# Loading the first end batches of expert rows after the tiles that hold tokens

## What was changed

VectorE counts the tiles that hold tokens: with U of them (`SURE` plus the last of `I2F`), it works out how many lie in even and in odd positions, times 16, the increment of one DMA on its semaphore. SyncE reads the two numbers and waits for so many scatters on each semaphore, then loads the first four batches, and only behind these loads waits for all 113 scatters. The rest of the end stage is as it was.

```diff
+        tiles_of = k.take(2, parts=1, dt=I32)
+        tilef = k.take(2, parts=1)
...
+            sp.wait_ge(pads_zeroed, 32)
+            sp.wait_ge(tiles_counted, 1)
+            stored = [sp.value_load(tiles_of[0:1, b:b + 1], min_val=16, max_val=(SLOT_TILES + 1) // 2 * 16) for b in range(2)]
+            for b in range(2):
+                sp.wait_ge(yo_stored[b], stored[b])
+            for n in range(DEEP):
+                load_y(n)
             sp.wait_ge(yo_stored[0], (SLOT_TILES - SLOT_TILES // 2) * 16)
             sp.wait_ge(yo_stored[1], SLOT_TILES // 2 * 16)
-            sp.wait_ge(pads_zeroed, 32)
-            for n in range(DEEP):
-                load_y(n)
...
+            def used_tiles():
+                op(dve.tensor_scalar(tilef[:, 1:2], I2F[0:1, NX - 1:NX], 0.5, 0.5 * SURE - 0.25, ALU.mult, ALU.add))
+                op(dve.tensor_scalar(tilef[:, 1:2], tilef[:, 1:2], ROUND, None, ALU.add))
+                op(dve.tensor_scalar(tilef[:, 1:2], tilef[:, 1:2], ROUND, None, ALU.subtract))
+                op(dve.scalar_tensor_tensor(out=tilef[:, 0:1], in0=I2F[0:1, NX - 1:NX], scalar=float(SURE), in1=tilef[:, 1:2], op0=ALU.add, op1=ALU.subtract))
+                op(dve.tensor_scalar(tiles_of, tilef, 16.0, None, ALU.mult))
+                dve.sem_inc(tiles_counted, 1)
...
+                elif i == 28:
+                    used_tiles()
```

More of the change, by code:

```diff
@@ L387, in gnn_moe_kernel @@
         f_x2, f_step, f_read, f_var, f_sd, f_stat, f_norm, f_scaled, f_z, f_out = (sem(f"final_{n}") for n in ("x2", "step", "y_read", "var", "sd", "stat", "norm", "scaled", "residual", "out"))
-        pads_zeroed = sem("pads_zeroed")
+        pads_zeroed, tiles_counted = sem("pads_zeroed"), sem("used_tiles_counted")
         out_stored = [sem(f"out_stored{i}") for i in range(2)]
```

## The computation

```python
x = x + gnn(layernorm(x), edge_attr, u, W1, b1, W2, b2, src, dst)     # 100000 edges
# mixture of experts: 16 experts, 2 chosen for each row
x2 = layernorm(x)
topk_vals, topk_idx = top_k(x2 @ gate_w + gate_b, 2)
w = softmax(topk_vals)
expert_out = relu(x2 @ w1[e] + b1[e]) @ w2[e] + b2[e]                 # 256 -> 512 -> 256
y = x2 + sum over the two chosen experts of w * expert_out
out = x + layernorm(y) * gamma + beta
```

## The kernel as it stood

| what | before |
|---|---|
| time, median of 3 | 1329.76 us |
| the profiled execution: its own time | 1334.45 us |
| the profiled execution: its span | 1332.7 us |
| TensorE busy | 1185.9 us (89%) |
| VectorE busy | 788.0 us (59%) |
| granted clock of TensorE, mean | 0.909 |
| granted clock, 1200 to 1220 us | 1.00 |
| granted clock, 1230 to 1332 us | 0.50 |

### Profiler output for the unedited kernel

One profiled execution on the slowest core, in us unless ns is written; L12 is line 12 of the kernel. 1 busy time (PEld: TensorE's weight loads), 2 busy tenths in 40 slices (PEclk: granted clock), 3 DMA queues, 4 the chain that ended last, 5 costly groups with the idle time before them and its releaser, 6 DMA issues.

```text
span 1332.7 us, 28448 instructions
## 1 busy us (share of the span) xinstructions
PE 1185.9 (89%) x6684; PEld 1003.7 (75%) x6685; DVE 788.0 (59%) x3039; ACT 646.1 (48%) x1969; POOL 773.3 (58%) x1061
## 2 busy tenths in 40 slices
PE   2003999999999999999999989999999999999798
PEld 1003888888888888878888888899999999997343
DVE  4999999899799899903534014542222222222886
ACT  5963556655665665655664332223333333333554
POOL 4876666666666667666754235556666666663222
PEclk7555999999999999989999989999999999998555
DMA  9986677768758775592110348856666666664763
GB/s 313 287 269 232 201 275 284 283 237 318 256 215 294 276 239 189 218 334 80 47 45 28 115 155 296 269 174 205 212 212 204 211 212 211 210 212 123 244 203 93
DMA packets 131029, 282.67 MB, mean 212 GB/s; under 512 B 25609, under 2 KB 38283, under 8 KB 130821
## 3 DMA queue, kind: packets, MB, share of 16 engines
q1 hardware_dynamic: 93937, 218.40, 48.3%
q0 software_dynamic: 26048, 43.47, 10.4%
q10 hardware_dynamic: 10964, 19.96, 4.4%
HBM read 167.27 MB, written 114.25 MB: 211 GB/s over the span
## 4 chain that ended last, share of the span: by engine, by line
PE 63%; DMA 10%; issue 9%; POOL 8%; ACT 7%; POOLq 2%; DVE 1%; ACTq 1%; SPq 0%; DVEq 0%
PE ps L1158 14%; PE ps L1166 13%; PE ps L1048 8%; PE ps L1034 7%; PE ps L1036 7%; DMA mem<-piece_carry,mem 4%; PE ps L1199 3%; PE ps L1201 3%; POOL mem L571 2%; POOL mem L572 2%; PE ps L1144 2%; DMA mem<-x_normed,mem 2%; DMA mem<-in_dst_dram,mem 2%; POOL mem L554 2%; ACT mem L728 1%
## 5 line engine op out<-in xcount | busy, mean ns | idle before, releaser
L924 ACT ACTIVATE mem<-ps,mem 128x128 f32<-128x128 f32 x452 | 128.9, 368 | 306.8 <-PE ps L1158 304.8
L1158 PEld LDWEIGHTS ps<-mem 128*128 128x128 f32 x1808 | 221.4, 194 | 7.9 <-issue 3.0
L1158 PE MATMUL ps<-mem 128*128 128x128 f32 x1808 | 223.9, 278 | 1.5 <-issue 1.5
L1034 PE MATMUL ps<-mem 128*128 128x250 f32 x800 | 208.5, 383 | 13.5 <-ACT mem L826 11.9
L1166 PE MATMUL ps<-mem 128*128 x904 | 215.7, 382 | 2.8 <-issue 2.6
L1253 DVE TENSOR_TENSOR_SCAN mem<-ps,mem 128x80 f32<-128x80 f32 x960 | 207.9, 297 | 0.3
L1257 DVE TENSOR_TENSOR_SCAN mem<-ps,mem 128x80 f32<-128x80 f32 x960 | 207.8, 302 | 0.0
L1036 PE MATMUL ps<-mem 128*128 128x250 f32 x800 | 204.4, 378 | 0.0
L664 POOL DMA_INDIRECT expert_rows<-mem x113 | 113.5, 1004 | 126.9 <-DVE mem L1515 112.6
L1048 PE MATMUL ps<-mem 128*125 128x256 f32 x800 | 181.0, 379 | 0.7 <-ACT mem L826 0.7
L1166 PEld LDWEIGHTS ps<-mem 128*128 128x128 f32 x904 | 163.5, 191 | 22.7 <-issue 4.9
(11 more groups left out here) (252 smaller groups left out, 1696.1 us busy)
## 6 DMA issues: line engine op xcount, KB each, us to landing
mem<-in_L_ffn_w_dram SPq DMA_DIRECT2D x129, 512.0 KB, 9.4
run_sum<-mem SPq DMA_DIRECT2D x80, 480.0 KB
run_max<-mem SPq DMA_DIRECT2D x80, 480.0 KB
mem<-in_edge_attr_dram SPq DMA_DIRECT2D x72, 480.0 KB, 8.0
mem<-expert_rows SPq DMA_DIRECT2D x22, 512.0 KB, 5.4
x_rows<-mem ACTq DMA_DIRECT2D x25, 256.0 KB, 4.0
x_normed<-mem ACTq DMA_DIRECT2D x25, 256.0 KB
mem<-in_x_dram ACTq DMA_DIRECT2D x24, 256.0 KB, 4.1
```

The lines of the kernel that those rows point to most:

```text
L924: ins = act.activation(hT[b][:, c, :], bank(2 + b, c * P, (c + 1) * P), ACT.Relu, bias=eb1c[:, bass.ds(e, 1), c])
L1034: pe.matmul(h, W1x[:, c, hc * P:(hc + 1) * P], XT[b][:, c, :], start=(c == 0), stop=False)
L1158: ins = pe.matmul(bank(2 + b, f * P, (f + 1) * P), w1now[q][:, c, f * P:(f + 1) * P], XgT[b][:, c, :], start=(c == 0), stop=(c == DC - 1))
```

## On the chip

The kernel needs nearly the same time, 0.32% less.

| | before | after |
|---|---|---|
| time, median of 21 runs each | 1330.06 us | 1326.38 us |
| ratio, with its 95% interval | | 0.9968 (0.9955 to 0.9981) |
| the profiled execution: its own time | 1334.45 us | 1346.18 us |
| the profiled execution: its span | 1332.7 us | 1344.3 us |

The ratio stands for a gain of 0.0032 x 1330 = 4.3 us, by the interval 2.5 to 6.0 us: faster, but by about half of the 8 us forecast. The profiled execution of the changed kernel was already some 20 us later at its first tile (801.64 against 780.89), so its trace is read by differences.

What follows compares the result with a forecast made beforehand. The end stage was taken as bound by TensorE at half clock; closing its 8.1 us gap before the third batch would gain about 8 us, carried to the end. Forecast 1322.0 us, 8 times in 10 between 1319.5 and 1325.0.

Steps and rivals of the forecast that it cites:

- the 8 us forecast: End stage: TensorE's gap of 8.1 us closes almost wholly, and TensorE carries the gain, about 8 us, to the end.
- The gain in the end stage: Start of end stage: VectorE's waits of 6.83 and 2.36 us for expert rows vanish if first loads land in time.
- TensorE's gap of 8.1 us: Before TensorE's third batch, idle 1233.09 to 1241.23: first final addition ends at about 1233.1, closing it almost wholly.
- TensorE carries it to the end: From the third batch on: TensorE needs 8 us per batch, VectorE's additions end 7.28 us apart, so TensorE stays the bound.
- That the loads land in time: Before the last tile is done: first loads land; some 20 us are left and about 3.5 MB fit in.
- an estimated 20 us: Before the end stage: about 7 of 113 tiles estimated empty, leaving some 20 us for the early loads.
- The count of the tiles fits into VectorE's idle time: Tile loop: the five small VectorE operations of the count should fit into its idle time there.
- the cost of the loads to the last tiles: Last tiles: loads contend with gathers and scatters; 10 us or more, about 1332 us, held unlikely; slower by over 0.2% 0.03.
- a delay of 1 us: Last tiles: with DMA engines two thirds idle, contention from the loads likelier costs 1 us than 10 us or more.

## Afterwards

### Why the prediction was wrong in its size

The kernel became 4.3 us faster, where about 8 us were forecast. The main cause of the measured outcome is a gain of 7.8 us in the end stage, since VectorE no longer waits 6.83 and 2.36 us there for the first expert rows, of which the early loads give back about 2 us by slowing a gather and scatters of the last tiles.

**The gain in the end stage: right in its size.** The forecast was that VectorE would no longer wait for the first two batches of expert rows, and that TensorE's gap of 8.1 us before its third batch would close. Counted from VectorE's bias addition of the last tile, the third batch starts 19.18 us later before the change and 11.35 us later after it: 7.83 us. The gap itself closed to 0.65 us in one trace of the change. In the other 4.48 us of it are left, but there TensorE had done its first two batches at full clock and was ahead; the third batch waits for VectorE's first final addition all the same.

**TensorE carries it to the end: right.** Its last eleven batches took 87.9 us before and after, at a granted clock of 0.50.

**That the loads land in time: right.** The first was issued 18.4 us ahead of the last bias addition (1223.04 and 1241.41), for an estimated 20 us, and VectorE waited for none of the first two batches.

**The count of the tiles fits into VectorE's idle time: doubtful.** With the five operations of the count alone added to the kernel before, it stood at 0.9983 of its time (0.9961 to 1.0005), and from tile 20 to tile 55, where they run, it took 135.98 us as before. But in all six traces of kernels with the count VectorE stands 4.2 us before its bias addition of tile 56, where the one trace of the kernel before has 1.52 us, and 1.1 to 1.4 us are lost by tile 62. What causes this was not tried.

**The failed step: the cost of the loads to the last tiles.** The prediction argued from DMA engines that were two thirds idle, named a delay of 1 us as the likelier one, and put none into the sum of 8 us. The last tiles lost 1.77 us in one trace of the change and 2.08 us in another. Free bandwidth told here that the bytes fit; it didn't tell how long a small transfer between them takes. While the loads ran, with the DMA engines 77% and then 97% busy, the last gather took 7.0 us from its issue to TensorE's start. The scatter of tile 108 took 7.4 to 7.8 us in the two traces; without loads beside it a scatter of these tiles took 2.65 us. TensorE stood waiting for the gather, since it brings a tile's input, and VectorE for the scatter, since it frees the buffer of a tile's output. With the early loads left out, the loss was 0.01 us; with 1.5 MB in place of 3.5 MB, 0.79 us; with the loads put behind the last gather, 2.99 us, since the scatters of the tiles 109 and 110 were hit instead.

The Trainium skill, "DMA: Bandwidth & Descriptors", section "Issuing engines are not separate DMA queues", states that DMAs from SyncE, ScalarE and GpSimd run on the same 16 DMA engines and interleave. The traces agree: beside SyncE's loads GpSimd's scatters took 5.6 us and more, in place of 2.65 us.

**What stays open.** From tile 108 to the end the two traces of the change gained 6.1 and 5.4 us; the runs gave 4.3 us (2.5 to 6.0) in one series and 6.0 us (2.8 to 9.0) in another. The 1.4 and 1.3 us that these two traces lost around tile 56 would leave 4.7 and 4.1 us, near the first series; that is a likely reason and not a shown one. Five of the seven traces reached the bias addition of tile 108 at 1202.75, 1204.66, 1204.88, 1207.60 and 1208.07 us, a spread of 5.3 us ahead of all that the loads change (the other two had been some 20 us late from the first tile on), so whole runs can't resolve 1 us here. The forecast of 1322.0 us also stood on three runs of before (1329.76), where 21 runs gave 1330.06 us; and its range, up to 1325.0 us, asked for at least 4.8 us of gain, which leaves too little room for a loss of 2 us beside this spread.

### What to carry to other kernels

When loads are pulled ahead into a stage whose engines are busy, take off their effect on the small gathers and scatters that the stage waits for: read how close each of these comes to its consumer, not only how much bandwidth is free. Early loads need only be as large as what is needed first; in one trace, 1.5 MB in place of 3.5 MB kept the whole gain of the end stage and lost 0.8 in place of 1.8 to 2.1 us. And where whole runs scatter by several microseconds, measure such a change inside the trace, between two events that enclose it.

### What the runs showed of the hardware

The clock granted to TensorE in the first 100 us was 0.58 in some executions and 1.00 in others (in the next 100 us 0.87 and 1.00 in the two shown below), which moves the mean clock from 0.91 to 0.956. It brought no time: of the 21 runs of the changed kernel, six with a mean of 0.955 to 0.958 have a median of 1326.0 us, thirteen with 0.910 to 0.917 one of 1326.4 us. TensorE works for only 9 of the first 100 us. The first window of a second execution of the changed kernel:

```profile
0.00:100.00 100.00, 9.16 (x27) 6.20 (x28) 79.64 (x341) 69.24 (x230) 67.80 (x73) 0.58 0.93 289
```

and of the kernel that loads only two of the four batches early:

```profile
0.00:100.00 100.00, 9.29 (x27) 6.28 (x28) 79.85 (x342) 68.86 (x228) 67.89 (x73) 1.00 0.93 290
```

In the end stage the clock stayed at 0.50 for all 87.9 us, although TensorE had no idle time: in the first trace of the change two matmuls of 512 columns took 1.12 us in the first two batches and 2.07 us from the third on.

GpSimd stood 5.16 to 5.17 us before the scatter of tile 110 in four of the kernels (before the change, with the early loads left out, with the count alone, and with the loads behind the last gather), whether loads ran beside it or not. In the last of them the bias addition that the trace names as the end of the wait in the others, that of tile 111, had not yet been done. What fills this time was not tried. The bias addition of the last tile waits for this scatter (2.67 us in the kernel before), so it also sets when the last tile is done.
